# The end of a mixture-of-experts layer: who adds the gathered rows, in what order they are fetched, and in how many transfers each tile is stored

## The diff under test

The twelve gathers of the second pass that GpSimd does not add are issued in front, before its own additions. Tiles 4 to 7 get their second row from TensorE: the identity times the x2 tile, plus a diagonal matrix of the weights times the gathered rows, summed in a PSUM bank; ScalarE makes the diagonals, copies the sums to SBUF and stores them. VectorE's seven first additions run four before and three behind its last eviction, ahead of the wait for the second pass, and its second additions go from twelve to eight. Every tile that SyncE and ScalarE store goes out in one transfer in place of four.

```diff
+    POOLS, TURNS, FIRSTS, LEAD = 4, 4, 9, 3
+    OTHERS = POOLS + TURNS
+    BEFORE_LAST = 4
...
+        diag = [sb(f"c_diag{i}", [P, P]) for i in range(TURNS)]
...
+        sums = [G, U, TX, TH]
...
-                for t in range(ST):
-                    eng.dma_start(out[:, k * ST + t, :], rt.x2[t * sh.B:(t + 1) * sh.B, k, :]).then_inc(dve_out[half], 16)
-            eng.wait_ge(dve_out[half], 16 * ST * len(mine))
+        def store_rows(eng, k, done):
+            eng.dma_start(out_tiles[k], rt.x2[:, k, :]).then_inc(done, 16)
+
+        def store_added(eng, k):
+            half = (k - OTHERS) % 2
+            eng.wait_ge(dve_added, k - OTHERS + 1)
+            store_rows(eng, k, dve_out[half])
...
+                if i:
+                    for other in range(own, TOKEN_TILES):
+                        gather(other)
                 for k in range(own):
...
-                    for other in range(own + k * others // own, own + (k + 1) * others // own):
+                    for other in range(own + k * others // own, own + (k + 1) * others // own) if not i else ():
                         gather(other)
...
+            pe.wait_ge(others_in[1], 16 * (TOKEN_TILES - POOLS))
+            for i in range(TURNS):
+                k = POOLS + i
+                pe.wait_ge(diag_made, i + 1)
+                pe.wait_ge(pool_added, k + 1)
...
+                pe.matmul(sums[i][:], ident[:], rt.x2[:, k, :], start=True, stop=False)
+                pe.matmul(sums[i][:], diag[i][:], y[TOKEN_TILES + k], start=False, stop=True).then_inc(sum_full, 1)
...
+            act.wait_ge(weights_made, 2)
+            for i in range(TURNS):
+                act.activation(diag[i][:], ident[:], ACT.Copy, scale=weight[1][:, POOLS + i:POOLS + i + 1]).then_inc(diag_made, 1)
             take_h(TILES - 1)
-            store_rows(act, 1)
+            mine = range(OTHERS + 1, TOKEN_TILES, 2)
+            for i in range(TURNS):
+                k = POOLS + i
+                act.wait_ge(sum_full, i + 1)
+                act.copy(rt.x2[:, k, :], sums[i][:]).then_inc(sum_taken, 1)
+                act.wait_ge(sum_taken, i + 1)
+                store_rows(act, k, act_out)
+                if i < len(mine):
+                    store_added(act, mine[i])
...
-            low_h(TILES - 1)
-            take_y(TILES - 1, 0, TILES // 2)
-
-            dve.wait_ge(weights_made, 2)
-            dve.wait_ge(dve_in, 16 * (TOKEN_TILES - FIRSTS) + 16 * (TOKEN_TILES - POOLS))
...
-            for k in range(POOLS, TOKEN_TILES):
-                if FIRSTS <= k + 1 < TOKEN_TILES:
-                    first(k + 1)
+            low_h(TILES - 1)
+            dve.wait_ge(weights_made, 2)
+            dve.wait_ge(others_in[0], 16 * (TOKEN_TILES - FIRSTS))
+            for k in range(FIRSTS, FIRSTS + BEFORE_LAST):
+                first(k)
+            take_y(TILES - 1, 0, TILES // 2)
+            for k in range(FIRSTS + BEFORE_LAST, TOKEN_TILES):
+                first(k)
+            dve.wait_ge(others_in[1], 16 * (TOKEN_TILES - POOLS))
+            for k in range(OTHERS, TOKEN_TILES):
                 second(k)
```

More of the change, by code:

```diff
@@ L1953, in experts @@
     TOKEN_TILES, ST = sh.N // P, P // sh.B
-    POOLS, FIRSTS, LEAD = 4, 9, 3
+    POOLS, TURNS, FIRSTS, LEAD = 4, 4, 9, 3
+    OTHERS = POOLS + TURNS
+    BEFORE_LAST = 4
     EPS = 1e-9
@@ L1990, in experts @@
         G, U, Dn, TX, TH = (psum(n) for n in ("f_G", "f_U", "f_Dn", "f_TX", "f_TH"))
+        sums = [G, U, TX, TH]
+        assert TURNS == len(sums) and OTHERS <= FIRSTS
         w_parts, w_high, tile_done = ex.w_parts, ex.w_high, sem("tile_done")
@@ L1999, in experts @@
         place_step, places_made = sem("c_place_step"), sem("c_places_made")
-        own_in, dve_in = [[sem(f"c_own_in{i}{s}") for s in range(LEAD)] for i in range(2)], sem("c_dve_in")
+        own_in, others_in = [[sem(f"c_own_in{i}{s}") for s in range(LEAD)] for i in range(2)], [sem(f"c_others_in{i}") for i in range(2)]
+        diag_made, sum_full, sum_taken, act_out = sem("c_diag_made"), sem("c_sum_full"), sem("c_sum_taken"), sem("c_act_out")
         weighted, pool_added, first_added, dve_added = sem("c_weighted"), sem("c_pool_added"), sem("c_first_added"), sem("c_dve_added")
@@ L2047, in _ @@
             store(TILES - 1, 0)
-            store_rows(sp, 0)
+            mine = range(OTHERS, TOKEN_TILES, 2)
+            for k in mine:
+                store_added(sp, k)
+            sp.wait_ge(dve_out[0], 16 * len(mine))
             for s in range(2):
@@ L2092, in gather @@
                                             in_offset=bass.IndirectOffsetOnAxis(ap=place[i][:, k:k + 1], axis=0)
-                                            ).then_inc(own_in[i][k % LEAD] if k < own else dve_in, 16)
+                                            ).then_inc(own_in[i][k % LEAD] if k < own else others_in[i], 16)
                 def add(k):
@@ L2170, in _ @@
             down(TILES - 1)
+            pe.wait_ge(others_in[1], 16 * (TOKEN_TILES - POOLS))
[3 more added lines that the diff above has]
+                pe.wait_ge(pool_added, k + 1)
+                if i == 0:
+                    pe.wait_ge(sg_ready, TILES)
+                if i == 1:
+                    pe.wait_ge(h_ready, TILES)
+                if i == 2:
+                    pe.wait_ge(xL_ready, TILES)
+                if i == 3:
+                    pe.wait_ge(hL_ready, TILES)
+                pe.matmul(sums[i][:], ident[:], rt.x2[:, k, :], start=True, stop=False)
+                pe.matmul(sums[i][:], diag[i][:], y[TOKEN_TILES + k], start=False, stop=True).then_inc(sum_full, 1)
         @block.scalar
@@ L2201, in _ @@
             body(TILES - 1, 0, False)
+            act.wait_ge(weights_made, 2)
+            for i in range(TURNS):
+                act.activation(diag[i][:], ident[:], ACT.Copy, scale=weight[1][:, POOLS + i:POOLS + i + 1]).then_inc(diag_made, 1)
             take_h(TILES - 1)
-            store_rows(act, 1)
+            mine = range(OTHERS + 1, TOKEN_TILES, 2)
[7 more added lines that the diff above has]
+                    store_added(act, mine[i])
+            for k in mine[TURNS:]:
+                store_added(act, k)
+            act.wait_ge(act_out, 16 * TURNS)
+            act.wait_ge(dve_out[1], 16 * len(mine))
         @block.vector
```

## The program it belongs to

```python
def _L0_ffn_ref(x, gate_w, gate_up_proj, down_proj):
    hidden = x.reshape(-1, H)                       # 2048 tokens x 512
    routing_weights = softmax(hidden @ gate_w.T)    # 8 experts
    topk_weights, topk_indices = top_k(routing_weights, 2)
    topk_weights = topk_weights / (sum(topk_weights) + EPS)
    routed = scatter of topk_weights to (tokens, experts), normalised again
    gate, up = split(hidden @ gate_up_proj[e], 2)
    expert_outputs = (silu(gate) * up) @ down_proj[e]
    out = sum over e of expert_outputs * routed
x = x + _L0_ffn_ref(_layernorm(x), ...)
```

## The kernel as it stood

| | us |
|---|---|
| Time, median of 3 runs | 1277.75 (1276.49 to 1280.62) |
| Profiled execution: its own time | 1277.44 |
| Its span | 1275.6 |
| Second pass: first and last gather issued | 1219.36, 1252.68 |
| Last matmul of the tile loop starts | 1254.74 |
| VectorE's additions at the end: first starts, last ends | 1259.32, 1271.99 |
| float32 matmul 128x128 by 128x512 (L417), mean of one | 0.606 |
| ScalarE, PSUM to SBUF, 128x512 (L2183), mean of one | 0.58 |
| x2 tile stored by GpSimd in one transfer: median to landing, of 4 | 7.6 |
| `y_rows` tile stored by SyncE in one transfer, 256 KB: median to landing from 1195 on | 3.1 |

### Its profile

The page is one execution under the profiler, slowest core; times in us unless marked ns, Lnnn a source line. Parts: engine busy times, 40 slices in busy tenths (PEclk is TensorE's granted clock), DMA queues, the critical chain, the costliest instruction groups (busy, mean ns, idle before and its releaser), DMA issues. The chain is left out here.

```text
span 1275.6 us, 29826 instructions
## 1 busy us (share of the span) xinstructions
PE 1181.5 (93%) x10328; PEld 725.0 (57%) x10329; DVE 760.9 (60%) x1548; ACT 451.4 (35%) x1006; POOL 590.2 (46%) x625
## 2 busy tenths in 40 slices
PE   2899999999999999999989789998499999999993
PEld 1444443444444444444447567776388888888882
DVE  5555567555567555577359768887744344344445
ACT  3434455434455434455135334544112112112110
POOL 1123333223332223332129658997198763640972
PEclk9999999999999999999999789999699999999997
DMA  9645764545765546664555547842214444412556
GB/s 328 247 159 193 241 239 168 179 168 201 239 230 166 177 167 213 239 223 157 191 173 154 169 148 225 254 143 101 83 50 164 159 154 164 152 62 77 163 169 185
DMA packets 127154, 225.49 MB, mean 177 GB/s; under 512 B 11976, under 2 KB 68424, under 8 KB 122992
## 3 DMA queue, kind: packets, MB, share of 16 engines
q1 hardware_dynamic: 110880, 181.32, 42.7%
q0 software_dynamic: 10288, 33.57, 7.8%
q10 hardware_dynamic: 5920, 9.72, 2.4%
HBM read 178.95 MB, written 45.61 MB: 176 GB/s over the span
## 5 line engine op out<-in xcount | busy, mean ns | idle before, releaser
L340 POOL TENSOR_TENSOR wb<-wb,w 128x512 f32<-128x512 f32 x120 | 149.4, 1279 | 330.6 <-ACT wb L526 330.6
L410 PE MATMUL S<-ctxT,x 32*64 32x416 f32 (+1 forms) x4096 | 185.5, 511 | 13.4 <-DVE ctxT L666 13.4
L410 PEld LDWEIGHTS S<-ctxT,x 32*64 32x64 f32 x4096 | 110.7, 133 | 89.6 <-issue 43.7
L648 DVE STREAM_TRANSPOSE ctxT<-ctx_one 128x1024 f32<-128x1024 f32 (+1 forms) x128 | 115.2, 947 | 20.4 <-DMA ctx_one<-in_ctx_dram 20.2
L445 PE MATMUL O<-ctx_one,probsT 128*64 128x512 f32 (+1 forms) x448 | 110.6, 609 | 0.0
L540 ACT ACTIVATE x<-S,w2R,w3R 128x128 f32<-128x128 f32 x256 | 93.6, 492 | 19.2 <-PE S L401 19.2
L2058 POOL TENSOR_TENSOR w_low<-w_low,w_high 128x2048 fp32r<-128x2048 f32 x21 | 96.8, 4611 | 1.7
L2229 DVE TENSOR_TENSOR f_hL<-f_TH,f_hH 128x512 fp32r<-128x512 f32 x39 | 27.0, 692 | 116.8 <-ACT f_hH L2183 116.8
L2188 ACT ACTIVATE sg<-f_G 128x512 f32<-128x512 f32 x39 | 23.4, 599 | 200.7 <-PE f_G L2135 200.7
L2133 PE MATMUL f_G<-w_high,f_xH 128*128 x156 | 61.8, 396 | 17.1 <-DVE f_xL L2223 17.1
L526 ACT ACTIVATE wb<-w,hcb 128x512 f32<-128x512 f32 x120 | 77.6, 746 | 0.0
(11 more groups left out here) (294 smaller groups left out, 2578.3 us busy)
## 6 DMA issues: line engine op xcount, KB each, us to landing
ctx_one<-in_ctx_dram SPq DMA_DIRECT2D x64, 512.0 KB, 4.4
x<-in_ctx_dram SPq DMA_DIRECT2D x16, 1536.0 KB, 9.7
ctx_two<-in_ctx_dram SPq DMA_DIRECT2D x16, 1536.0 KB
ctx_one<-in_ctx_dram SPq DMA_DIRECT2D x64, 256.0 KB, 5.2
w_low<-_L_ffn_gate_up_proj_dram POOLq DMA_DIRECT2D x10, 1024.0 KB, 8.0
f_xz<-routed_x SPq DMA_DIRECT2D x156, 64.0 KB
routed_y<-f_yt SPq DMA_DIRECT2D x39, 256.0 KB, 2.1
routed_y<-zero SPq DMA_DIRECT2D x24, 256.0 KB, 10.4
```

Source lines behind the costliest of these rows:

```text
L340: pool.tensor_tensor(wb[:, slot, b], wb[:, slot, b], w0[:, c], ALU.add).then_inc(wb_ready, 1)
L410: last = pe.matmul(S[64 * b:64 * b + 64, a, 0:tiles * Q], qr[a * Q:(a + 1) * Q, k, 64 * b:64 * b + 64], ctxT[a * Q:(a + 1) * Q, 0:tiles, b ...
L648: return dve.transpose(ctxT[:, pos:pos + n, b], src[:, i:i + n, :].rearrange("p t (k r) -> p t k r", r=Q))
```

## Expected

The store queue, no longer VectorE (1266.8 alone), was to bound the end: stores from around 1258, 11.0 us for twelve tiles, end between 1267 and 1270, taken as 1268.6, 7 us off the span; predicted 1270.8 us, range 1267.5 to 1274.5.

## On the chip

Change in run time: +1.4%.

| | before | after |
|---|---|---|
| Time, median, us | 1278.51 (1276.49 to 1280.62, 4 runs) | 1295.94 (1294.72 to 1296.65) |
| Ratio, 95% interval | | 1.0135 [1.0116, 1.0154] |
| Span of the profiled execution | 1275.6 | 1293.7 |
| VectorE's last eviction starts | 1255.16 | 1255.59 |
| VectorE's last addition ends | 1271.99 | 1263.56 |

The change made the kernel 17 us slower. Up to the last eviction the two executions differ by 0.4 us, so all of it lies behind. (An eviction is VectorE's copy of a finished product out of PSUM.) VectorE is done 8.4 us earlier, and yet the span goes on for 30 us more.

A forecast was written before the change was run, and what follows sets the result against it.

The forecast's parts named there:

- Rate of the stores: End of kernel: twelve 256 KB tiles, 3.15 MB, leave at about 285 GB/s at full share, in 11.0 us.
- Gathers off the path: End of kernel: twelve gathers in front, last issued near 1237, land before TensorE is done; about 3.5 us wait goes.
- VectorE's end: After the last eviction: 3 + 8 additions, 7.3 us, remain, so VectorE ends near 1263.2, 8.8 us earlier.
- TensorE's sums: Behind the tile loop: eight float32 matmuls, at most 0.6 us each, from about 1255 to 1259.
- ScalarE's copies: At the end, ScalarE copies in 0.6 us each, off the path.
- ScalarE as a queue of its own: No term for this at the end; the prediction only put ScalarE's copies at 0.6 us each, off the path.
- The gathers disturbing the tile loop: Packed gathers stall TensorE's last four tiles some 2 us each; end slips 8 us, 1279 to 1283 us; slower 0.05.

The follow-up runs named there:

- 8 outside: Changed kernel, one transfer per tile, output pattern with 8 outside and 16 rows inside, GpSimd's four tiles too; 1282.88 us in one run.

## Review

### Why the prediction was wrong

It forecast 7 us less and the kernel became 17 us slower (ratio 1.0135 [1.0116, 1.0154]).

The main cause is the one transfer per tile. The store of a 128-row tile writes rows at (t, b), 4 values of t outside and 32 batches inside, and as one transfer from SyncE or ScalarE it ran on about 4 of the 16 DMA engines: a share of 0.26 and 97 to 102 GB/s from 1262 to 1292, with the end of the span at 1293.7, where the four 32-row transfers of before had 0.71 and 202 GB/s. Twelve tiles of 256 KB at 102 GB/s are 31 us. With this edit alone, put into the kernel before, the time rose from 1277.24 to 1299.06 us. With it alone taken out of the changed kernel, it fell from 1295.94 to 1279.92 us. With one transfer kept and only the nesting turned to 32 outside, the changed kernel took 1271.60 us, its stores at up to 357 GB/s.

Point by point:

- **Rate of the stores: the step that failed.** The prediction took the queue's rate from the 64 KB stores of before (202 GB/s at 0.71, so 285 GB/s at full share) and applied it to a transfer of another shape. Full share was never reached: 0.26 and 102 GB/s. The 11 us for twelve tiles were 31 at that rate, and 35.8 us from ScalarE's first store to the end of the span. With four transfers of 64 KB kept, the rate did hold: 257 GB/s at 0.92 is about 279 at full share. The profile before had a hint: GpSimd's store of a tile, with this very pattern in one transfer, took a median of 7.6 us to land, against 3.1 us for a plain 256 KB tile of `y_rows`. The prediction made no use of it. With 8 outside the same GpSimd store landed in 4.1 to 4.5 us (5.7 to 7.2 in the changed kernel), though other traffic in those stretches was not held equal.
- **Gathers off the path: right.** The last of the twelve gathers in front was issued at 1236.17, and neither VectorE nor TensorE waited for them at the end; the 3.46 us for which VectorE had stood idle before its additions are gone.
- **VectorE's end: right.** Forecast 8.8 us earlier at 1263.2, measured 8.4 us earlier at 1263.56, with four first additions in the idle time before the eviction.
- **TensorE's sums: mis-sized.** Eight float32 matmuls were put at no more than 0.6 us each, from the mean of the profile's rows, and were to end at 1259 (eight times 0.6 from 1255 would itself be 1259.8). Each matmul is two rows, and the pairs start 0.86 us apart: the eight lasted from 1255.39 to about 1262.4. The prediction called ScalarE's copies off the path; in the changed kernel, and with 32 outside too, the last two of them were on the chain that ended last, and with 32 outside all eight matmuls were as well.
- **ScalarE as a queue of its own: missed.** Its copies, its waits for VectorE and its issues share one stream. In the changed kernel a copy whose sum was ready since about 1262.4 started at 1272.17, after ScalarE had been held for 8.43 us by two issues; as the DMA share stayed at 0.26 throughout, it is not shown that this hold cost time at the end. With four transfers per tile, 32 issues of some 0.45 us and the copies kept ScalarE until 1276.60, and the kernel was no faster than before (1.0016 [1.0004, 1.0029]), though VectorE was done early there too.
- **The gathers disturbing the tile loop, the way to a slower time that was named: did not happen.** The DMA share from 1219 to 1237 rose from 0.61 to 0.81, and the last eviction started at 1255.59 against 1255.16, within what the profiled executions differ by (1254.42 to 1258.01). The time ended on the slower side by another way.

With the stores nested 32 outside, the whole change gains some 5 us: the stretch from the last eviction to the end was 15.3 us against 20.4 before. That this time, 1271.60 us, lies within the forecast range of 1267.5 to 1274.5 does not bear the forecast out: it needed another pattern and a higher rate, and the chain that ended last then ran through TensorE's sums and ScalarE's copies, which the forecast had as no limit, while the DMA share stood at 0.93 to 0.97 from 1258 to 1266. A pattern that has 32 outside and keeps the order of the rows was not tried; the one used permutes the rows within a tile. How much of the 5 us is due to each of the early gathers, the sums by TensorE, fewer issues and the higher rate of the stores is open.

### What to carry to other kernels

Before joining several transfers into one, read the outermost count of both access patterns as they will be after: 4 outside cost three quarters of the DMA engines here, although the transfer became larger and the issues fewer. A flat DMA share of 0.26 or 0.52 with everything else idle was the mark of it here. And an engine that issues stores is held by its own issues (8.43 us by two of them here), so compute behind them in the same stream waits as well.

The Trainium skill, in "DMA: Bandwidth & Descriptors", section "Why a DMA increments its semaphore by 16 and not by 1", gives the rule to check with: the number of DMA engines is the largest number up to 16 that divides both outermost counts other than 1. Here it would be 4, 8 and 16 for 4, 8 and 32 against 128 partitions, and the shares of 0.26, 0.52 and 0.97 agree.

### What the runs showed of the hardware

- The share of the DMA engines during stores from 128 partitions followed the outer count of the output's pattern: 0.26, 0.52 and 0.97 for 4, 8 and 32.
- At a high share, transfers of 256 KB moved more than those of 64 KB: 357 GB/s at 0.97 (about 368 at full share, by division) against 257 at 0.92 (about 279). The two runs also differ in the order in which rows are written, so the size is not shown to be the reason.
- The issue of a transfer on ScalarE took 0.55 to 0.96 us while the stores drained at 357 GB/s, and up to 9.2 us while they drained at 102 GB/s; it held up the engine's next instruction.
